# Query inputs of two cross-attention layers moved to GpSimd, and one scalar product folded into the rounding of a self-attention

### Which function is being tuned?

```python
def layer0(x, ctx):                       # cross-attention, no bias
    q = rmsnorm(x, g_q) @ Wq; k = rmsnorm(ctx, g_c) @ Wk; v = rmsnorm(ctx, g_c) @ Wv
    return rmsnorm(x + attention(q, k, v) @ Wo, g_out)
def layer1(x, ctx, mask):                 # cross-attention, relu on q, k, v
    q, k, v = relu(x @ Wq.T + bq), relu(ctx @ Wk.T + bk), relu(ctx @ Wv.T + bv)
    a = attention(q, k, v, row_mask=mask)             # b, h, q, d
    return a.transpose(0, 1, 3, 2).reshape(x.shape) + x
def layer2(x, ctx):                       # cross-attention and MLP
    x = x + attention(x @ Wq + bq, ctx @ Wk + bk, ctx @ Wv + bv) @ Wo + bo
    return x + gelu(x @ W1 + b1) @ W2 + b2
def layer3(x, ctx):                       # quantised to 8 bits
    h = layernorm(x)
    attn = softmax(fq(q) @ fq(k).T * SCALE)           # self-attention, 1024 keys
    x = x + fq(attn, dw, 0, 8) @ fq(v) @ wo + bo      # fq: round(x / dw), clip, * dw
    x = x + quantised_cross_attention(layernorm(x), ctx)
    return x + gated_ff(layernorm(x))
```

### Which lines change?

For layers 1 and 2 the input products leave VectorE's program and are made on GpSimd, a pair at a time: for layer 1 two products with the row's scale, a wait, and one product with the row vector; for layer 2 one addition. In the self-attention VectorE's product of the reciprocal with 1/step (rfac) is gone; GpSimd's rounding multiplies by both scalars, where its second factor was the constant 1.0.

```diff
+            def pair_input(L, p):
+                x = X[:, 2 * p:2 * p + 2, :]
+                if L.i == 1:
+                    pool.wait_ge(signal("rstd"), 3 + 2 * p // CT)
+                    for t in (2 * p, 2 * p + 1):
+                        mm = g.tensor_scalar(X[:, t, :], X[:, t, :], rstd[1][:, t:t + 1], 1.0, ALU.mult, ALU.mult)
+                    mm.then_inc(signal("l1_scaled"), 1)
+                    pool.wait_ge(signal("l1_scaled"), p + 1)
+                    g.tensor_tensor(x, x, rows["L0_xattn_g_out"][:].unsqueeze(1).broadcast_to((P, 2, D)), ALU.mult).then_inc(L.s("xn"), 2)
+                else:
+                    pool.wait_ge(signal("a2_in"), 16 * (p // PRB + 1))
+                    g.tensor_tensor(x, A2[:, 2 * p:2 * p + 2, :], x, ALU.add).then_inc(L.s("xn"), 2)
...
+                        if t % 2 and following and following[0] in (L1, L2):
+                            pair_input(*following)
...
             def sa_round(k):
-                pool.wait_ge(signal("sa_fac"), k + 1)
+                pool.wait_ge(signal("sa_rec"), k + 1)
...
-                g.tensor_scalar(RB[k % SAN], EX[:, k % SAB, :], rfac[:, k % SAB:k % SAB + 1], 1.0, ALU.mult, ALU.mult).then_inc(signal("sa_rn"), 1)
+                g.tensor_scalar(RB[k % SAN], EX[:, k % SAB, :], rrec[:, k % SAB:k % SAB + 1], inv[:, 3:4], ALU.mult, ALU.mult).then_inc(signal("sa_rn"), 1)
...
             def query_input(L, t):
                 x = X[:, t, :]
-                if L.i == 1:
-                    if t % CT == 0:
-                        dve.wait_ge(signal("rstd"), 3 + t // CT)
-                    v.scalar_tensor_tensor(out=x, in0=x, scalar=rstd[1][:, t:t + 1], in1=rows["L0_xattn_g_out"][:],
-                                           op0=ALU.mult, op1=ALU.mult).then_inc(L.s("xn"), 1)
-                elif L.i == 2:
-                    if t % TB == 0:
-                        dve.wait_ge(signal("a2_in"), 16 * (t // TB + 1))
-                    v.tensor_tensor(x, A2[:, t, :], x, ALU.add).then_inc(L.s("xn"), 1)
-                elif L.i == 3:
+                if L.i == 3:
...
-            def sa_factor(k):
-                dve.wait_ge(signal("sa_rec"), k + 1)
-                v.tensor_scalar(rfac[:, k % SAB:k % SAB + 1], rrec[:, k % SAB:k % SAB + 1], inv[:, 3:4], None, ALU.mult).then_inc(signal("sa_fac"), 1)
```

More of the change, by code:

```diff
@@ L200, in program @@
         rrec = sb("rrec", [P, SAB])
-        rfac = sb("rfac", [P, SAB])
         SP = ps("SP", [P, NG, 512])
@@ L1462, in _ @@
                     sa_reciprocal(k - REC_LAG)
-                if 0 <= k - REC_LAG < SAH:
-                    sa_factor(k - REC_LAG)
                 for off, emit in ((6, sa_residual), (7, sa_statistics), (8, sa_aggregate)):
```

### What does the profiler show before the change?

The page is one execution under the profiler, slowest core; times in us unless marked ns, Lnnn a source line. Parts: engine busy times, 40 slices in busy tenths (PEclk is TensorE's granted clock), DMA queues, the critical chain, the costliest instruction groups (busy, mean ns, idle before and its releaser), DMA issues.

```text
span 1276.2 us, 19550 instructions
## 1 busy us (share of the span) xinstructions
PE 1006.7 (79%) x6991; PEld 583.4 (46%) x6991; DVE 873.3 (68%) x1465; ACT 703.1 (55%) x1384; POOL 600.5 (47%) x566
## 2 busy tenths in 40 slices
PE   4888878888899998777777777777745665799998
PEld 3656655565566665222232223322223443465565
DVE  2777999999722134788889999899846898412211
ACT  2456666565422224788888888888843454211110
POOL 2254353544500000688898889898842555200000
PEclk7789999999999999666667666667566777899999
DMA  7710001010000010397887887878850000000000
GB/s 200 186 12 1 1 22 51 18 50 1 1 1 1 0 67 1 85 163 160 160 166 160 162 161 166 159 159 172 153 97 1 1 1 1 1 17 1 16 16 17
DMA packets 308299, 89.49 MB, mean 70 GB/s; under 512 B 292396, under 2 KB 306670, under 8 KB 307950
## 3 DMA queue, kind: packets, MB, share of 16 engines
q1 hardware_dynamic: 308205, 88.28, 32.8%
HBM read 16.31 MB, written 4.83 MB: 17 GB/s over the span
## 4 chain that ended last, share of the span: by engine, by line
PE 35%; DVE 21%; POOL 17%; issue 15%; DMA 6%; POOLq 3%; ACT 3%; SPq 1%; DVEq 0%; ACTq 0%
POOL E L519 11%; PE MP L765 9%; PE SP L885 9%; DVE nmx L1435 6%; PE SP L786 4%; DVE mx L1218 4%; DVE sm L1235 3%; POOLq L444 3%; PE SP L814 2%; DMA AT<-E 2%; POOL ET L509 2%; DVE X L1257 2%; PE MP L700 2%; DMA QTr<-E 1%; DVE X L1262 1%
## 5 line engine op out<-in xcount | busy, mean ns | idle before, releaser
L519 POOL TENSOR_SCALAR E<-hT,rfac 128x1024 uint8<-128x1024 f32 x256 | 287.3, 1124 | 52.8 <-DVE rfac L1443 46.5
L1435 DVE TENSOR_REDUCE nmx<-SP 128x1 f32<-128x1024 f32 x171 | 207.7, 1215 | 14.9 <-PE SP L836 14.2
L1095 ACT ACTIVATE hT<-SP,nms 128x1024 f32<-128x1024 f32 x171 | 190.6, 1115 | 5.6
L836 PE MATMUL SP<-kq,ET 128*128 128x512 bf16 x342 | 149.8, 534 | 16.7 <-ACT hT L1095 12.9
L1001 ACT ACTIVATE ET<-TP 128x512 f32<-128x512 f32 (+3 forms) x192 | 95.4, 525 | 98.1 <-PE TP L667 97.5
L442 POOL TENSOR_TENSOR E<-E,rec 128x1232 f32<-128x1232 f32 x32 | 72.7, 2273 | 118.5 <-DVE rec L1240 85.4
L1218 DVE TENSOR_REDUCE mx<-SP 128x16 f32<-128x1232 f32 x64 | 91.4, 1428 | 41.5 <-PE SP L648 32.3
L442 POOL TENSOR_TENSOR hT<-hT,rec 128x1232 f32<-128x1232 f32 x32 | 73.2, 2287 | 90.1 <-DVE rec L1240 64.5
L885 PE MATMUL SP<-XT,big 128*128 128x512 f32 x256 | 110.6, 593 | 1.5 <-ACT XT L955 1.5
L1435 DVE TENSOR_REDUCE nmx<-TP 128x1 f32<-128x1024 f32 x85 | 103.3, 1215 | 8.5 <-PE TP L836 8.5
L509 POOL TENSOR_TENSOR ET<-kq,head_of 128x256 bf16<-128x256 bf16 x128 | 78.2, 614 | 48.3 <-DVE V L1428 48.3
(11 more groups left out here) (223 smaller groups left out, 2069.8 us busy)
## 6 DMA issues: line engine op xcount, KB each, us to landing
X<-in_x SPq DMA_DIRECT2D x4, 512.0 KB, 6.8
big<-in_L_xattn_W SPq DMA_DIRECT2D x2, 1024.0 KB, 9.8
scratch<-AT SPq DMA_DIRECT2D x4, 512.0 KB, 2.7
A<-scratch SPq DMA_DIRECT2D x2, 1024.0 KB, 5.4
big<-in_L_xattn_ff_w SPq DMA_DIRECT2D x1, 2048.0 KB, 7.5
out<-X SPq DMA_DIRECT2D x4, 512.0 KB, 2.9
w_L_xattn_ff_w<-in_L_xattn_ff_w SPq DMA_DIRECT2D x1, 1024.0 KB, 7.5
AT<-E SPq DMA_TRANSPOSE x64, 2.8
```

Of the source, the lines that this page charges most:

```text
L519: g.tensor_scalar(RB[k % SAN], EX[:, k % SAB, :], rfac[:, k % SAB:k % SAB + 1], 1.0, ALU.mult, ALU.mult).then_inc(signal("sa_rn"), 1)
L836: mm = pe.matmul(sa_bank[k % SAS][:, c, :], QM[:, h, :], KT1[:, h // HH, at:at + 512], start=True, stop=True)
L1095: s.activation(EX[:, i, :], sa_bank[k % SAS].rearrange("p a n -> p (a n)"), ACT.Exp, bias=nms[:, i:i + 1], scale=sim_reg, accum_out=rsum[: ...
L1435: v.tensor_reduce(nmx[:, k % SAB:k % SAB + 1], sa_bank[k % SAS].rearrange("p a n -> p (a n)"), AX, ALU.max, negate=True).then_inc(signal(" ...
```

### What were the times without the change?

| what | before |
|---|---|
| median of 3 runs | 1274.26 us (1272.47 to 1276.96) |
| profiled execution, its own time | 1277.9 us |
| its span | 1276.2 us |
| busy TensorE / VectorE / ScalarE / GpSimd | 1006.7 / 873.3 / 703.1 / 600.5 us |
| mean granted TensorE clock | 0.829 of full speed |
| chain that ended last, by engine | PE 35%, DVE 21%, POOL 17%, issue 15%, DMA 6% |

### What was expected?

VectorE was taken to set the pace in the cross layers, with TensorE the next limit, and GpSimd to be fullest in the self-attention. The sum was 1274 - 22 - 12 = 1240 us, range 1220 to 1260.

### Faster or slower?

About level: a run takes 0.34% more time than it did.

The changed kernel takes 1280.48 us (median of 20 runs, 1275.68 to 1284.50) against 1276.30 us of the kernel before in the same comparison: a ratio of 1.0034, 95% interval 1.0021 to 1.0047. It is slower by a third of a per cent. The profiled execution has a span of 1278.7 us (1276.2 before).

A forecast was written before the change was run, and what follows sets the result against it.

The forecast's parts named there:

- a gain of 22 us in the cross layers: Cross layers 1 and 2: input products leave VectorE for GpSimd; at most 30 us over 16 pairs, taken as 22 us.
- one of 12 us in the self-attention: Self-attention: taking the 0.214 us factor out of VectorE, 256 times, gives back GpSimd idle time, 12 us.
- VectorE is full, GpSimd has idle time, so the pair shrinks to what TensorE needs: Cross layers: VectorE falls from 11.56 to 8.86 us a pair, TensorE needs 9.65, so a pair gains at most 1.9 us.
- a slower rounding: Self-attention: second scalar read from memory adds 0.2 us a head, 51 us in all, making 1303 us; chance of slower 0.07.
- the 2.70 us of VectorE for two inputs: Cross layers: the next layer's two input products take 2.70 of VectorE's 11.56 us a pair, which the change removes.
- TensorE's need as 9.65 us a pair: Cross layers: TensorE, busy 100.19/120 of the time, needs about 9.65 us a pair, which limits the gain.
- the 30 us: Cross layers: the most that the 16 pairs of layers 1 and 2 can gain, at 1.9 us a pair.
- a third of some 35 us: Self-attention: share of GpSimd's idle time taken to come back once the factor leaves VectorE, 12 us.

### Why was the prediction wrong?

The forecast was 1240 us, 34 us less; the kernel became 4 us slower. It summed a gain of 22 us in the cross layers and one of 12 us in the self-attention.

**The main cause.** The inputs of layer 1 were put behind the multiplication of the probabilities in GpSimd's program, and TensorE has to transpose that input before the same probabilities. That puts the input's 2.33 us into the loop from scores to scores, and TensorE, after waiting for it, ran its next work at half of its clock, which cost about 1.4 us more a pair (an estimate, worked out in the last section). A pair of tiles takes 13.55 us where it took 11.56, and the eight pairs with layer 1's inputs 110.9 us instead of 97.3 (+13.6). With the inputs alone moved to GpSimd the kernel took 1288.5 us, 0.9% more than before. With the same instructions emitted ahead of the probabilities, mostly in time in which GpSimd idles anyway, those eight pairs took 82.0 us and the whole kernel 1246.4 us, 2.5% less than before. The place in the queue decides, not the engine.

**The step that failed: "VectorE is full, GpSimd has idle time, so the pair shrinks to what TensorE needs".** The busy shares were right: VectorE 117.00 of 120 us, GpSimd 54.38. But idle time helps only where the new work stands in the program. GpSimd's idle time lay ahead of the multiplications of the probabilities, waiting for VectorE's reciprocal (4.82 and 2.15 us in a pair of the old kernel); the change puts the inputs after a multiplication, where TensorE waits for them 2.53 us a pair. The changed kernel says so (`pair_input` follows `probabilities` in the step of every odd tile), and the prediction did not follow the chain from GpSimd to its consumer. It even lacked a rival for this; the rival that it did name was a slower rounding.

**A reading that misled: the 2.70 us of VectorE for two inputs.** They looked like work. One product takes 0.39 us; the other was held until GpSimd's multiplication ended (2.47 us). The input was therefore ready 0.3 us after the probabilities in the old kernel; in the new one it starts there.

**The bound came out in its number, in part by luck.** The prediction took TensorE's need as 9.65 us a pair. With the inputs ahead of the probabilities layer 1's last pairs take 9.74 and 9.73 us (starts at 192.74, 202.48 and 212.21 us), and TensorE is busy 113.11 of 120 us from 180 to 300 us. But the 9.65 mixed a busy share over pairs of both layers, ten in 118.56 us, with the 11.56 us of one pair of layer 1; in those last two pairs TensorE is busy 18.03 of 19.47 us, 9.0 us a pair, and the chain of waits runs through ScalarE as well. Layer 2's pairs settle at 10.6 us. Nor were the 30 us a ceiling: both layers together gave back (97.3 - 82.0) + (98.1 - 82.3) = 31 us, where 22 were taken. The gain was there to be had; the change as made did not reach it.

**Layer 2 gained a little.** Its input is one instruction of 1.27 us, and VectorE, which does residuals there as well, had been the fullest engine (37.02 of 40 us from 300 to 340 us, 31.85 after): 12.04 us a pair against 12.9, 94.2 against 98.1 us for eight. That this is why layer 2 gained where layer 1 lost was not tested by itself.

**The self-attention: right mechanism, wrong size.** Forecast -12 us. Alone, this part took the kernel to 1273.7 us, a ratio of 0.9974 (0.9950 to 0.9997), about -3 us; three profiles with the same self-attention show -4.8 us with it alone, -7.7 in the whole change and -2.8 with the inputs moved ahead. The term that was mis-sized is the rounding: it was taken to stay at 1124 ns and went to 1197 (17.4 us over 256), since its second factor is now a scalar read from memory. Put back to a constant (and the product with 1/step left out) it took 1129 ns, and the self-attention 399.7 us, 14.4 less than before, near the 12 that were forecast. The prediction did name this slowdown as its way to the other side, at 0.2 us a head; it is 0.07. The idle time was mis-sized too: the forecast took a third of some 35 us, having set 256 roundings and 120 masks against a stretch of 402 us that held 246 and 115. Its own row shows 50.2 us ahead of the rounding. Over all 256 that idle time fell from 52.8 to 26.7 us, by a half and not a third.

**What stays open.** After the factor left VectorE, making the rounding 68 ns shorter gave back about 6 of 18 us. Something beside GpSimd holds the self-attention then; of the 39.6 us of idle time left ahead of the rounding 35.1 end with VectorE's reciprocal, but no run here tells what holds that back.

### What carries over to other kernels?

Before moving work to an engine with idle time, look where in its program the idle time lies and who consumes the result: an in-order engine gives its idle time only to what stands ahead of the wait. Where the moved work needs nothing of the step that it stands in, as here, emit it before the instruction that waits, not after; here that one move was worth 34 us, eight times the measured loss. And when an instruction's median is several times its shortest (1432 against 391 ns for the products here), look for what it waits for: here most of its length was waiting, and the useful question was when its result is ready, before and after the move.

### What did the runs show of the hardware?

TensorE's clock fell after the wait. Windows of TensorE in the changed kernel (busy, granted clock, DMA share, GB/s):

```profile
185.00:187.00 2.00, 2.00 (x44) 1.00 0.00 0
187.00:190.00 3.00, 0.88 (x14) 1.00 0.20 78
190.00:191.00 1.00, 0.59 (x5) 0.97 0.75 291
191.00:192.00 1.00, 1.00 (x6) 0.50 0.00 0
192.00:193.00 1.00, 1.00 (x6) 0.50 0.00 0
193.00:194.00 1.00, 1.00 (x14) 0.50 0.00 0
194.00:196.00 2.00, 2.00 (x19) 0.91 0.00 0
```

Its matmuls there (start, us), and below them the same transposes and scores with the inputs ahead of the probabilities:

```profile
184.80 0.81 PE L658 MATMUL SP<-kq,QTr 32*128 32x154 f32 x16
...
190.41 0.66 PE L631 MATMUL TP<-ident,X 128*128 128x128 f32 x4 [2.53 <-POOL X L461]
190.91 2.39 PE L682 MATMUL TP<-ident,E 128*128 128x128 f32 x10
193.23 1.33 PE L658 MATMUL SP<-kq,QTr 32*128 32x154 f32 x16
```
```profile
195.27 0.60 PE L683 MATMUL TP<-ident,E 128*128 128x128 f32 x4
...
196.12 0.93 PE L683 MATMUL TP<-ident,E 128*128 128x128 f32 x6 [0.25 <-ACT XTt L983]
...
196.98 0.81 PE L659 MATMUL SP<-kq,QTr 32*128 32x154 f32 x16
```

After some 2.5 us without work, waiting for the input, TensorE runs at half of its clock (0.50, the 1.2 GHz level) from about 191 to 194 us, just when the transposes and scores that the next steps wait for are its work: 16 score products took 1.33 us there and 0.81 us at 184.80, at the full clock; ten transposes took 2.39 us, against 0.60 + 0.93 = 1.53 with the inputs ahead. By these rows the lower clock cost 0.52 + 0.86, about 1.4 us a pair: an estimate, out of the 13.55 - 9.74 = 3.8 us between the pairs of the two kernels. Between 129 and 240 us the mean granted clock was 0.88; with the inputs ahead of the probabilities it was 1.00 from 120 to 212 us. So the wait cost more here than its own length, and part of the 34 us that the move gave back is clock.

A GpSimd `tensor_scalar` of 128 x 1024 elements took 1197 to 1209 ns with both scalars in memory (three runs) and 1124 to 1129 ns with the second as a constant (three runs). The spacing of starts bears this out: two roundings and a mask took 536.91 - 534.14 = 2.77 us back to back before, and 545.48 - 542.55 = 2.93 us after. The Trainium skill, page "Perfetto Trace Analysis", section "GPSIMD Engine Instruction", advises to time GpSimd by such spacings and not by the reported spans; here both give about 0.08 us an instruction.
